# Second attention of a fused two-layer kernel: scores laid out slot-innermost, values normalised behind the sums, more slots on GpSimd; second routing by tanh

## The edit

The scores and weights are stored with the slot as the innermost index. The weights are not scaled any more: DVE and GpSimd multiply values with the plain exponentials, for which ACT takes the exponential of DVE's slots a second time, into a bank. The inverse of the sums is spread by ACT over the 8 features, transposed by PE, read by ACT with the style scale, and DVE multiplies it onto the summed values (`normalised`) where ACT read them before. GpSimd takes 10 slots in the first three pairs and 6 in the last. The keys lie in three banks, so that the first pair is copied alone; one bank holds the output projection instead of two. GpSimd splits the weights of two experts ahead of the attention, after the last sum of the first layer, instead of one before it and one behind the attention. The first two `first_product` of the second layer stand before the last logits. The second routing works on logits and takes the two shares from a tanh of half their gap. Of the diff, the parts that only split the routing into two functions and add semaphores are left out.

```diff
...
+KEY_BANK = (1, 3, 2, 2)
+VALUE_SLOTS = (6, 6, 6, 10)
...
+        total = sb("total", [128, 2, H1])
+        inv = sb("inv", [128, 2, 2, H1])
...
-        gram = val[:, 4:6, :].rearrange("p t (s h) -> p t s h", s=H1)
-        amat = val[:, 6:8, :].rearrange("p i (t s h) -> p i t s h", t=2, s=H1)
+        gram = val[:, 4:6, :].rearrange("p t (h s) -> p t h s", s=H1)
+        amat = val[:, 6:8, :].rearrange("p i (t h s) -> p i t h s", t=2, s=H1)
...
+        inv_t = early[:, 2 * NEAR * D + 2 * SEQ:2 * NEAR * D + 6 * SEQ].rearrange("p (i t c) -> p i t c", i=2, t=2)
+        inv_wide = early[:, 2 * NEAR * D + 6 * SEQ:2 * NEAR * D + 10 * SEQ].rearrange("p (i t c) -> p i t c", i=2, t=2)
...
-        total = bank[0][:, 2 * H1:4 * H1].rearrange("p (t h) -> p t h", t=2)
-        near_weights = bank[0][:, 4 * H1:4 * H1 + 2 * NEAR * H1].rearrange("p (t s h) -> p t s h", t=2, s=NEAR)
...
+        def near_soft(q, t):
+
+            n = VALUE_SLOTS[q]
+            tiles = view(bank[0], 2 * H1, [[H1 * n, 2], [n, H1], [1, n]])
+            return tiles if t is None else tiles[:, t, :, :]
...
-                    if c < end:
+                    if c < end and (layer == 0 or c >= first + 2):
...
-            for half in range(HALVES):
-                mm(bank[1 + half][:], C("ident"), view(C("kb"), 0, [[0, PER_HALF], [1, 128]]),
+            for at, count in ((0, 2), (2, 2), (4, 4)):
+                mm(bank[KEY_BANK[at // 2]][:, 0:128 * count], C("ident"), view(C("kb"), 0, [[0, count], [1, 128]]),
                    start=True, stop=False, skip_group_check=True)
-            for half in range(HALVES):
-                pe.wait_ge(x1_done, half + 1)
-                if half == 0:
+            for b in range(BATCH):
+                if b % PER_HALF == 0:
+                    pe.wait_ge(x1_done, b // PER_HALF + 1)
+                if b == 0:
                     pe.wait_ge(wmod_done, HALVES)
-                for b in range(half * PER_HALF, (half + 1) * PER_HALF):
-                    m = mm(bank[1 + half][:, SEQ * (b % PER_HALF):SEQ * (b % PER_HALF + 1)],
-                           x1[:, SEQ * b:SEQ * (b + 1)], wmod[:, b, :],
-                           start=False, stop=b % PER_HALF == PER_HALF - 1, skip_group_check=True)
-                m.then_inc(kx_mm, 1)
-
-            def output(b):
-                pe.wait_ge(att_read, b + 1)
-                if b >= 2:
-                    pe.wait_ge(mo_done, BATCH + b - 1)
-                mm(bank[5 + b % 2][:, 0:SEQ], C("wo_t"), att_t[:, b % 2, :]).then_inc(mo_mm, 1)
-
-            for b in range(BATCH):
+                at = SEQ * (b % 2 if b < PER_HALF else b - PER_HALF)
+                m = mm(bank[KEY_BANK[b // 2]][:, at:at + SEQ], x1[:, SEQ * b:SEQ * (b + 1)], wmod[:, b, :],
+                       start=False, stop=b in (1, 3, 7), skip_group_check=True)
+                if b % PER_HALF == PER_HALF - 1:
+                    m.then_inc(kx_mm, 1)
+
+            def slot_sums(b):
 
                 if b >= 2:
                     pe.wait_ge(att_read, b - 1)
                 for n in range(H1):
                     if n == 0:
                         pe.wait_ge(prod_near, b + 1)
-                    elif n == NEAR:
+                    elif n == VALUE_SLOTS[b // 2]:
                         pe.wait_ge(prod_far, b + 1)
-                    m = mm(bank[3 + b % 2][:, 0:128], prod[:, b % 2, 128 * n:128 * (n + 1)], C("ident"),
+                    m = mm(bank[4 + b % 2][:, 0:128], prod[:, b % 2, 128 * n:128 * (n + 1)], C("ident"),
                            start=n == 0, stop=n == H1 - 1, is_transpose=True)
                 m.then_inc(att_mm, 1)
-                if b >= 1:
-                    output(b - 1)
-                if b >= 2:
-                    logits(1, b - 2)
+
+            def inverse_spread(q):
+
+                pe.wait_ge(inv_spread, q + 1)
+                if q >= 1:
+                    pe.wait_ge(inv_read, 2 * q)
+                for t in range(2):
+                    m = mm(bank[1][:, SEQ * t:SEQ * (t + 1)], inv_wide[:, q % 2, t, :], C("ident"),
+                           is_transpose=True)
+                m.then_inc(inv_tr, 1)
+
+            def output(b):
+                pe.wait_ge(att_read, b + 1)
+                if 1 <= b < BATCH - 1:
+                    pe.wait_ge(mo_done, BATCH + b)
+                mm(bank[OUT_BANK(b)][:, 0:SEQ], C("wo_t"), att_t[:, b % 2, :]).then_inc(mo_mm, 1)
+
+            for q in range(BATCH // 2):
+                if q >= 1:
+                    output(2 * q - 2)
+                    output(2 * q - 1)
+                slot_sums(2 * q)
+                inverse_spread(q)
+                if q >= 1:
+                    logits(1, 2 * q - 2)
+                    logits(1, 2 * q - 1)
+                slot_sums(2 * q + 1)
+            output(BATCH - 2)
+            ahead = FIRST_CHUNK[JOBS_PER_LAYER]
+            first_product(ahead)
             output(BATCH - 1)
+            pe.wait_ge(inv_read, BATCH)
+            first_product(ahead + 1)
             logits(1, BATCH - 2)
             logits(1, BATCH - 1)
             experts(1)
...
-                activate(gram[:, :, 1:H1 // 2, H1:2 * H1], gram[:, :, 1:H1 // 2, 0:H1], ACT.Copy).then_inc(doubled, 1)
+                activate(gram[:, :, H1:2 * H1, 1:H1 // 2], gram[:, :, 0:H1, 1:H1 // 2], ACT.Copy).then_inc(doubled, 1)
                 act.wait_ge(doubled, q + 1)
-                activate(gram[:, :, NEAR:H1, 0:H1],
-                         view(gram[:], 2 * H1 + H1 - 1, [[2 * H1 * H1, 2], [2 * H1 - 1, H1 // 2 - 1], [1, H1]]),
+                activate(gram[:, :, 0:H1, NEAR:H1],
+                         view(gram[:], H1 + (H1 - 1) * NEAR, [[2 * H1 * H1, 2], [H1, H1], [H1 - 1, H1 - NEAR]]),
                          ACT.Copy).then_inc(far_done, 1)
 
             def soft(q):
 
                 act.wait_ge(sub_done, q + 1)
-                pair = amat[:, q % 2, :, :, :].rearrange("p t s h -> p (t s h)")
-                activate(pair, pair, ACT.Exp, scale=float(D1) ** -0.5).then_inc(soft_exp, 1)
+                activate(near_soft(q, None), amat[:, q % 2, :, :, 0:VALUE_SLOTS[q]], ACT.Exp,
+                         scale=float(D1) ** -0.5).then_inc(soft_exp, 1)
+                act.wait_ge(soft_exp, q + 1)
+                pair = amat[:, q % 2, :, :, :].rearrange("p t h s -> p (t h s)")
+                activate(pair, pair, ACT.Exp, scale=float(D1) ** -0.5).then_inc(soft_all, 1)
+
+            def inverse_wide(q):
+
+                act.wait_ge(inv_made, q + 1)
+                if q >= 2:
+                    act.wait_ge(inv_tr, q - 1)
+                activate(inv_wide[:, q % 2, :, :].rearrange("p t (h d) -> p t h d", h=H1),
+                         view(inv[:, q % 2, :, :], 0, [[H1, 2], [1, H1], [0, D1]]), ACT.Copy).then_inc(inv_spread, 1)
+
+            def inverse_read(q):
+
+                act.wait_ge(inv_tr, q + 1)
+                if q >= 2:
+                    act.wait_ge(att_read, 2 * q - 2)
+                for t in range(2):
+                    activate(inv_t[:, q % 2, t, :], bank[1][:, SEQ * t:SEQ * (t + 1)], ACT.Copy,
+                             scale=style[:, 1, 2 * q + t:2 * q + t + 1]).then_inc(inv_read, 1)
 
             def block_output(b):
 
                 act.wait_ge(mo_mm, BATCH + b + 1)
-                activate(mo[:, SEQ * b:SEQ * (b + 1)], bank[5 + b % 2][:, 0:SEQ],
+                activate(mo[:, SEQ * b:SEQ * (b + 1)], bank[OUT_BANK(b)][:, 0:SEQ],
                          ACT.Identity, scale=demod[:, 1, b:b + 1], bias=C("ob1")).then_inc(mo_done, 1)
 
-            def routing(layer):
-                act.wait_ge(rt_sub, layer + 1)
-                activate(rt[:, 1, :, :], rt[:, 0, :, :], ACT.Exp).then_inc(rt_exp, 1)
+            def gap_tanh():
...
+                act.wait_ge(rt_sub, 2)
+                activate(rs[:, 5, :, :], rs[:, 4, :, :], ACT.Tanh, scale=0.5).then_inc(rt_exp, 1)
...
+                    if c == FIRST_CHUNK[JOBS_PER_LAYER] + 2:
+                        gap_tanh()
...
+            for at, count in ((0, 2), (2, 2), (4, 4)):
+                act.wait_ge(kx_mm, at // PER_HALF + 1)
+                activate(kx2[:, at:at + count, :].rearrange("p b (n c) -> p b n c", n=2),
+                         view(bank[KEY_BANK[at // 2]], 0, [[128, count], [0, 2], [1, 128]]), ACT.Copy).then_inc(kx_dup, 1)
+                if at == 2:
                     far_scores(0)
                     soft(0)
-            for b in range(BATCH):
-                if b % 2 == 0 and b + 2 < BATCH:
-                    far_scores(b // 2 + 1)
-                    soft(b // 2 + 1)
-
-                act.wait_ge(att_mm, b + 1)
-                if b >= 2:
-                    act.wait_ge(mo_mm, BATCH + b - 1)
-                activate(att_t[:, b % 2, :], bank[3 + b % 2][:, 0:128], ACT.Copy,
-                         scale=style[:, 1, b:b + 1]).then_inc(att_read, 1)
-                if b >= 1:
-                    block_output(b - 1)
+            for q in range(BATCH // 2):
```

(208 more changed lines are left out.)

39 lines of the change are left out of this document (removed).

## What the kernel has to compute

```python
def _L1_cond_ref(x, s, ...):                      # x: 8 x 128 x 128, s: 8 x 64
    kx = modulated_linear(x, s, k_aff_w, k_aff_b, k_w, k_b)
    kx = kx.reshape(B, N, H, D)                   # H = 16 heads, D = 8
    q = k = v = kx
    scores = jnp.einsum('bnhd,bnjd->bnhj', q, k) / math.sqrt(D)
    A = jax.nn.softmax(scores, axis=-1)
    out = jnp.einsum('bnhj,bnjd->bnhd', A, v).reshape(B, N, F)
    return modulated_linear(out, s, o_aff_w, o_aff_b, o_w, o_b)

def _L1_ffn_ref(x, router_w, w1, w2):
    logits = jnp.einsum('nc,ec->ne', xf, router_w)
    probs = jax.nn.softmax(logits, axis=-1)
    top_w, top_i = jax.lax.top_k(probs, 2)
    top_w = top_w / jnp.sum(top_w, axis=-1, keepdims=True)
    comb = jnp.einsum('nk,nke->ne', top_w, one_hot(top_i, E))
    h = gelu(jnp.einsum('nc,ech->enh', xf, w1))
    y = jnp.einsum('enh,ehc->enc', h, w2)
    return jnp.einsum('ne,enc->nc', comb, y)
x = x + _L0_ffn_ref(_L0_cond_ref(x, ...), ...)
x = x + _L1_ffn_ref(_L1_cond_ref(x, ...), ...)
```

## The kernel as it stood

| what | value |
|---|---|
| profiled execution, its own time | 331.06 us |
| its span | 328.9 us |
| busy: PE, DVE, ACT, POOL | 82%, 68%, 51%, 30% |
| chain that ended last, by engine | PE 60%, DVE 25%, ACT 5%, issue 5% |
| DVE busy in 180 to 210 us of the span | 9.93 of every 10 us |
| head products of the four pairs start (chain of waits) | 170.90, 178.73, 189.83, 200.94 us |
| last maximum subtracted, and its exponentials start (ACT) | 212.08 and 212.11 us |
| second routing starts on DVE | 222.55 us |
| `lower_part` of the first four expert chunks starts | 226.07, 227.18, 228.81, 230.24 us |
| `lower_part` of the fifth starts, ends, and its product on PE starts | 231.47, 232.16, 232.49 us |
| PE busy from 230 us to the end | 93.58 of 99 us |

### Profiler output for the unedited kernel

The page is one execution under the profiler, slowest core; times in us unless marked ns, Lnnn a source line. Parts: engine busy times, 40 slices in busy tenths (PEclk is TensorE's granted clock), DMA queues, the critical chain, the costliest instruction groups (busy, mean ns, idle before and its releaser), DMA issues.

```text
span 328.9 us, 4394 instructions
## 1 busy us (share of the span) xinstructions
PE 269.9 (82%) x1537; PEld 196.9 (60%) x1537; DVE 224.4 (68%) x379; ACT 167.6 (51%) x335; POOL 97.3 (30%) x76
## 2 busy tenths in 40 slices
PE   6858499888888889999970248588999999999994
PEld 1445366555666557677640238585767777777772
DVE  2189745555633877766888999978677657667565
ACT  1036434444443837777724032237756776776771
POOL 4283000000000056473440413480062652653110
PEclk9557555555556979999995596899999999999998
DMA  7633000000000002210020000002002202000001
GB/s 171 221 96 96 3 2 1 2 0 2 2 0 2 0 0 65 64 27 40 0 66 0 0 2 0 0 2 64 0 3 64 64 1 66 0 0 2 1 0 64
DMA packets 3155, 9.79 MB, mean 30 GB/s; under 512 B 365, under 2 KB 365, under 8 KB 3069
## 3 DMA queue, kind: packets, MB, share of 16 engines
q1 hardware_dynamic: 3134, 9.52, 9.9%
HBM read 8.99 MB, written 0.52 MB: 29 GB/s over the span
## 4 chain that ended last, share of the span: by engine, by line
PE 60%; DVE 25%; ACT 5%; issue 5%; DMA 3%; POOL 2%; ACTq 0%; DVEq 0%; POOLq 0%
PE bank L253 59%; DVE negm L822 5%; DVE early L960 3%; DVE val L967 3%; DMA early<-in_cond_pack 3%; DVE kop L781 1%; DVE bank L973 1%; DVE probs L1005 1%; DVE bank L986 1%; DVE g_lo L922 1%; ACT hi L557 1%; POOL w_lo L1054 1%; ACT L557 1%; DVE val L980 1%; ACT val L557 1%
## 5 line engine op out<-in xcount | busy, mean ns | idle before, releaser
L922 DVE TENSOR_TENSOR g_lo<-bank,g_hi 128x512 fp32r<-128x512 f32 x96 | 66.2, 691 | 42.8 <-ACT bank L557 41.6
L1064 POOL TENSOR_TENSOR x<-x,weighted 128x512 f32<-128x512 f32 x26 | 33.6, 1293 | 79.1 <-DVE weighted L909 58.9
L557 ACT ACTIVATE g_hi<-bank 128x512 fp32r<-128x512 f32 x64 | 38.3, 599 | 28.9 <-PE bank L253 28.9
L253 PE MATMUL bank<-g_hi,w_hi 128*128 128x512 f32 x96 | 41.8, 435 | 4.3 <-DVE g_lo L922 3.8
L253 PE MATMUL bank<-const,probs 128*128 128x128 f32 x128 | 20.4, 329 | 26.1 <-DVE probs L1005 26.1
L253 PE MATMUL bank<-mo_hi,w_hi 128*128 128x512 f32 x96 | 38.5, 401 | 0.3 <-DVE mo_lo L800 0.3
L557 ACT ACTIVATE bank<-bank 128x512 f32<-128x512 f32 x64 | 38.0, 594 | 0.0
L253 PE MATMUL bank<-mo_hi,w_lo 128*128 128x512 f32 x96 | 37.8, 393 | 0.0
L253 PE MATMUL bank<-g_hi,w_lo 128*128 128x512 f32 x96 | 37.8, 393 | 0.0
L253 PE MATMUL bank<-g_lo,w_hi 128*128 128x512 f32 x96 | 37.7, 393 | 0.0
L253 PE MATMUL bank<-mo_lo,w_hi 128*128 128x512 f32 x96 | 37.6, 392 | 0.0
(11 more groups left out here) (136 smaller groups left out, 470.0 us busy)
## 6 DMA issues: line engine op xcount, KB each, us to landing
raw<-in_w_layer SPq DMA_DIRECT2D x8, 512.0 KB, 3.6
raw<-in_w_layer SPq DMA_DIRECT2D x8, 256.0 KB, 2.7
early<-in_cond_pack SPq DMA_DIRECT2D x1, 1145.6 KB
xT<-in_x_t SPq DMA_DIRECT2D x1, 512.0 KB, 10.5
out_t<-x SPq DMA_DIRECT2D x2, 256.0 KB, 2.0
const<-in_const_pack SPq DMA_DIRECT2D x1, 469.0 KB, 11.0
projp<-in_proj_pack SPq DMA_DIRECT2D x1, 449.5 KB, 9.6
selp<-in_sel_pack SPq DMA_DIRECT2D x1, 64.0 KB, 10.9
```

Source lines behind the costliest of these rows:

```text
L253: return nc.tensor.matmul(dst, lhs, rhs, start=start, stop=stop, **kw)
L557: return nc.scalar.activation(dst, src, func, **kw)
L922: v.tensor_tensor(g_lo[:, c % 3, :], bank[1 + c % 3][:], g_hi[:, c % 3, :].bitcast(F32), ALU.subtract).then_inc(lo_done, 1)
L1064: p.tensor_tensor(x1[:, tokens], before[:, tokens], weighted[:, j % 2, :], ALU.add).then_inc(acc_done, 1)
```

## A guess before measuring

DVE alone was to bound 170.9 to 212.1 us, then a chain to the PE-bound experts. Last maximum 8 us earlier, mostly given back by the tail, left 1.3 to 2 us: 329.0 us predicted, range 325.0 to 331.3 us.

## Timing with the edit

Slower: a run takes 0.63% more time than it did.

The changed kernel took 332.61 us (median of 20 runs, 330.25 to 334.29), the kernel before 330.62 us (20 runs beside them, 327.68 to 332.63). The ratio is 1.0063, with a 95% interval of 1.0039 to 1.0086: slower by 0.4 to 0.9%, outside the forecast range and on its other side. Times are medians of all executions, while the ratios take only the fast ones and are not the plain quotient of two medians; only two executions here count as slow, both of the kernel with just the split put ahead (332.74 and 332.82 us), its profiled one among them.

What follows compares the result with a forecast made beforehand.

Steps and rivals of the forecast that it cites:

- DVE bounds the attention and gets faster: Second attention, 170.9 to 212.1 us: DVE alone bounds; a pair falls from 11.1 to about 9.25 us.
- The last maximum 8 us earlier: End of the attention's pairs on DVE: the last maximum is subtracted near 204.0 us, 8 us earlier.
- The head products were to start 1.35 us earlier: Start of attention: waiting weight split (half-token sum 1.95 to 0.69 us) and earlier first-key copy bring head products 1.35 us forward.
- DVE never idles there: Attention from 170.9 to 212.1 us: DVE alone bounds the kernel and never idles.
- The tail gives it back: After the last maximum: one output bank and ACT's order delay routing to 16.5 us, against 10.5 before.
- The routing between the lower parts: Second routing: DVE puts picks and output split between first lower parts; fifth ends at 230.9 us, against 232.2 before.
- The tanh may swap tables, and the clock may fall: Chunk stream, two swaps of 1.28 us each, or TensorE's clock in tail gaps: about 332 us; slower 0.13.

## Review

### Why the prediction was wrong

**The main cause of the outcome.** The changed kernel is slower because TensorE (PE) stands behind the read, by ScalarE (ACT), of the only output bank; this read stands in ACT's program behind the spread inverse, the copy that repeats the inverse of the sums over the features; and the spread inverse waits for the inversion of the next pair by VectorE (DVE). In the last pair, where nothing else fills the time, PE idled 4.82 us before it could project block 5, while the products of block 6 had been ready for about 4 us, and the sums of block 6 then ran mostly at the lower clock, 3.23 instead of 1.94 us. Two different edits show it: with ACT's output reads put ahead of the spread inverse the changed kernel took 325.87 us, and with a second output bank 326.12 us, against 332.61 us as changed and about 330.5 us before. Without this wait the whole change is a gain of 1.4 or 1.6% (four executions each, intervals 0.8 to 1.9% and 1.0 to 2.2%); with it, it is a loss of 0.6%. The forecast had this wait in its sum. What it had wrong is the gain set against it.

**DVE bounds the attention and gets faster: right.** The reductions of 1.03 and 1.02 us fell to 0.68 us, the value products of a block from 1.35 to 0.92 us, the scaling went, and a round with its normalisations took 9.3 us instead of 11.1 (from 187.96 to 197.26 us).

**The last maximum 8 us earlier: mis-sized, and this is the step that failed.** Counted from the end of the first layer (the start of its last-but-one scaled product on DVE) the last maximum was done after 40.3 us, against 46.2 us before: 5.9 us earlier. The forecast's own terms give 1.35 us ahead of the first head products, 0.4 in the first round (one reduction) and 6.1 in the three rounds behind it, 7.85 us together. Some 2 us of this did not come, in three places.
- The head products were to start 1.35 us earlier and started 0.65 us earlier (4.38 us behind that point, against 5.03). The sum over the first half of the tokens did take 0.69 instead of 1.95 us, but PE starts the keys only behind its fill of the banks with the bias, which took 1.9 us in both kernels; the keys began 2.66 us behind that point instead of 2.77. What was left is mostly ACT's shorter copy of the first keys, two blocks instead of four, 0.63 us from its start to the head products instead of 1.06. The forecast shortened one of two things that the keys wait for. This is read from the traces; no run moved the fill.
- The first round, from head products to head products, took 7.62 us, where 7.75 before less 0.4 makes 7.35. DVE waited 1.14 us in it for ACT's two mirror copies, which took 1.01 us together instead of 0.81 in the new layout. The forecast said that DVE never idles there; it had idled 0.95 us at this place before as well.
- The three rounds behind it, to the end of the last subtraction, were to take 27.3 us and took 28.3. Of this, 0.63 us is the value products of the last of them waiting for PE, whose sums of a block took 3.62 us there, with a granted clock of 0.50. This wait was gone when ACT read the outputs first: PE then began these sums 0.63 us earlier, counted from the same point.

Rows behind the three places, first of the kernel before, then of the kernel after (start, duration, instruction, idle before):

```profile
166.80 1.88 PE L253 MATMUL bank<-const 128*128 128x512 f32 x4
168.64 1.16 PE L253 MATMUL bank<-wmod,x 128*128 128x128 f32 x8
...
169.84 1.02 ACT L557 ACTIVATE val<-bank 128x1024 f32<-128x1024 f32 x1 [4.61 <-PE bank L253]
...
170.90 2.56 DVE L960 TENSOR_TENSOR early<-bank,val 128x2304 f32<-128x2304 f32 x1
...
176.99 1.02 DVE L973 TENSOR_REDUCE bank<-val 128x32 f32<-128x512 f32 x1 [0.95 <-ACT val L557]
```

```profile
167.99 1.89 PE L269 MATMUL bank<-const 128*128 128x256 f32 x6
...
169.72 2.19 PE L269 MATMUL bank<-wmod,x 128*128 128x128 f32 x16
...
170.81 1.09 ACT L596 ACTIVATE val<-bank 128x512 f32<-128x512 f32 x2 [4.39 <-PE bank L269]
...
171.44 2.56 DVE L1052 TENSOR_TENSOR early<-bank,val 128x2304 f32<-128x2304 f32 x1 [0.75 <-ACT val L596]
...
177.73 0.69 DVE L1065 TENSOR_REDUCE bank<-val 128x32 f32<-128x512 f32 x1 [1.14 <-ACT val L596]
...
196.72 3.62 PE L269 MATMUL bank<-const,probs 128*128 128x128 f32 x16
...
200.44 0.96 DVE L1089 TENSOR_TENSOR probs<-bank,val 128x768 f32<-128x768 f32 x1 [0.63 <-PE bank L269]
```

**The tail gives it back: right in mechanism, and in size partly by luck.** The chain bank, read, spread inverse, inversion was forecast, with the second routing starting 16.5 us behind the last maximum against 10.5 before; it was 16.8 us. But the forecast counted both sums at 1.94 us, and the first took 3.23 us at the lower clock. That 1.3 us was nearly made up elsewhere: block 5, for one, was summed 3.4 us after the last maximum (208.81 + 1.94 - 207.37) and not 4.2. The sum of the forecast was 8 us gained, 6 lost in the tail and 0.8 in the routing, so 1.3 us faster at the fifth lower part; measured from the end of the first layer it was 5.9 gained, 6.3 and 0.7 lost, and that part ended 1.2 us later.

**The routing between the lower parts: right in size.** The fifth lower part was forecast to end 10.4 us behind the routing's start and ended 10.35 us behind it (234.53 - 224.18). Alone on the kernel before, the new routing took 331.11 us, a ratio of 1.0003 (0.9970 to 1.0035), with 0.7 us more in that stretch; the old routing with the new attention took 333.25 us. So the new routing costs little, and by its place: with the split of the outputs and the first pick put into DVE's idle time ahead of the first lower part, and ACT's reads first, the kernel took 324.33 us, and the stretch was 1.40 us shorter.

**The tanh may swap tables, and the clock may fall.** A time of about 332 us was the forecast's case for these two, and the measured 332.61 us lies near it, but not for these reasons alone. There is no table load for the tanh: the trace has four in the span, before and after. The clock did fall in the longer gap, to 0.56 of full speed in the 3.5 us behind it, at a price of 1.3 us in the sums of block 6, and was back at full (1.00 from 219.5 us on) before the experts; all from the shares' copy on took 92.4 us in both kernels. The clock's price alone is about as large as the stage's whole loss of 1.1 us, so with full clock there and all else equal the stage would have come out about even (an estimate from 3.23 and 1.94 us), still short of the forecast gain.

**What stays open.** The stage was 1.1 us longer in the one pair of traces, and the medians of 20 runs differ by 2.0 us (interval 1.3 to 2.8 us). The start of the stage varied between 164.3 and 167.6 us over the profiled executions, later where the granted clock ahead of it was lower (1.00 down to 0.96 from 120 to 164 us), with no change in the computation ahead of it. How much of the remaining 0.9 us is that, and how much longer stretches at the lower clock in other executions, no run here separates; nor why the clock ahead of the stage differed. The 5.9 us by which the last maximum came earlier were not taken apart by runs; their parts are read from one trace of each kernel.

### What to carry to other kernels

When a result bank goes from two to one, write down for the engine that reads it what stands before that read in its own program: the producer inherits every wait of those instructions, and here that was the next pair's inversion. Put the read that frees a shared bank ahead of the work that waits for a later result. And before an earlier producer is counted as a gain, look at the consumer's own queue at that moment: here PE was still filling the banks with the bias.

### What was not expected of the hardware

ScalarE's copies of the same 224 elements per partition took 487 ns each with the slot innermost, against 391 ns with the head innermost, while its exponential of 512 elements took 631 ns in both kernels. The copies differ only in the order and the strides of their elements. DVE's reductions over the same 512 elements went the other way, from 1034 to 684 ns, when the reduced index became contiguous.

ScalarE, groups of instructions, first of the kernel before:

```profile
L557 ACT ACTIVATE val<-val 128x224 f32<-128x224 f32 x8 | 3.1, 391 | 13.5 <-DVE val L967 13.4
```

and of the kernel after:

```profile
L596 ACT ACTIVATE val<-val 128x224 f32<-128x224 f32 x8 | 3.9, 487 | 15.5 <-DVE val L1059 15.3
```
